# A decoder layer on one core: the next pair's bias add before the row scaling, first norms scaled on GpSimd, rotation ahead of the roots

### What is the reference?

```python
x = layernorm(x + attention(x))          # 16 heads of 16, rotary, causal softmax
x = layernorm(x + cross(x, ctx))         # two-way attention between x and ctx, and
                                         # gate * char2sub + (1 - gate) * sub2char
x = layernorm(x + ffn(x))                # rms norm, router over 16 experts, each expert
                                         # takes its top 512 of the 8192 tokens, gelu MLP
```

### Which lines change?

On VectorE the bias add of the next pair's queries and keys, and one add of cross values, move from the head of a pass to the end of the one before, between the second norm and the rms-normed rows; the first moments move one unit later, and router maximum and probabilities take both sequences of a pair in one instruction each. The scaling of the first norm goes from VectorE to GpSimd, behind the root. On GpSimd rotation and input split stand ahead of the first root, and the first gate step behind the second rotation. The context load is issued ahead of one input load.

```diff
 @block.sync, body(i)
                 load_x(sp, i + 2, 0)
-                load_x(sp, i + 2, 1)
                 if exists(i - 1):
                     need(sp, xscores_done, G * (i - 1))
                     sp.dma_start(cT_raw[:], d["cT"][:, :, bass.ts(back, GT)]).then_inc(cT_loaded, 16)
+                load_x(sp, i + 2, 1)
                 spread(i + 1, 0)
...
 @block.gpsimd, norm1_root(g, j)
-                pool.tensor_tensor(rstd1[:, j], rstd1[:, j], minus_half[:], ALU.pow).then_inc(rstd1_ready, 1)
+                pool.tensor_tensor(rstd1[:, j], rstd1[:, j], minus_half[:], ALU.pow).then_inc(rstd1_made, 1)
+                need(pool, kept, g)
+                need(pool, x1T_done, g)
+                need(pool, rstd1_made, n + 1)
+                hold_pool(pool, 1 + j)
+                pool.tensor_scalar(x1[:, j], pre1[:, j], mv1[:, j, 0:1], rstd1[:, j], ALU.subtract, ALU.mult).then_inc(x1_ready, 1)
...
 @block.gpsimd, body(i)
-                norm1_root(i - 1, 0)
                 rope_products_of(i + 1, 0)
                 rope_sums(i + 1, 0)
                 split_x(i + 1, 1)
+                norm1_root(i - 1, 0)
                 split_context(i - 1)
-                gate_ends(i - 2, 0)
                 norm1_root(i - 1, 1)
                 rope_products_of(i + 1, 1)
                 rope_sums(i + 1, 1)
+                gate_ends(i - 2, 0)
                 gate_ends(i - 2, 1)
...
 @block.vector (the function norm1 falls away)
-                need(dve, rstd1_ready, n - 1)
+                need(dve, x1_ready, n - 1)
...
+                dve.tensor_tensor(lg[:], bank[5][:, D:D + G * E].rearrange("p (j e) -> p j e", j=G), br[:].unsqueeze(1).to_broadcast(both),
+                                  ALU.add).then_inc(lg_step, 1)
+                need(dve, lg_step, g + 1)
+                dve.tensor_reduce(out=lmax[:], in_=lg[:], axis=AX_X, op=ALU.max, negate=True).then_inc(lmax_ready, 1)
...
+                dve.reciprocal(lrec[:], lsum[:]).then_inc(lrec_ready, 1)
+                need(dve, lrec_ready, g + 1)
+                dve.tensor_tensor(row[:, :, D:ROW], lexp[:], lrec[:].to_broadcast(both), ALU.mult)
+                dve.tensor_tensor(probs[:, bass.ts(g, G), :], lexp[:], lrec[:].to_broadcast(both), ALU.mult).then_inc(row_ready, 1)
...
 @block.vector, body(i)
-                    if s == 0:
-                        qk_out(i + 1, 0)
-                        values_out(i - 2, 0, 0)
                     if s == 2:
                         v_out(i, 1)
-                        for j in range(G):
-                            router_maximum(i - 3, j)
+                        router_maximum(i - 3)
...
                     if s == 0:
                         values_out(i - 2, 1, 0)
-                        norm1_stats(i - 1, 0)
                         cross_maxima(i - 2, 0)
                     if s == 1:
                         normalise_heads(i - 1, 1)
                         cross_maxima(i - 2, 1)
-                        norm1(i - 1, 0)
+                        norm1_stats(i - 1, 0)
...
                     if s == 4:
-                        for j in range(G):
-                            router_probs(i - 3, j)
+                        router_probs(i - 3)
                         v_out(i + 1, 0)
-                        norm1(i - 1, 1)
                         gate_out(i - 2, 0)
...
                         for j in range(G):
                             norm2(i - 2, j)
+                        values_out(i - 1, 0, 0)
+                        qk_out(i + 2, 0)
                         for j in range(G):
                             rms_norm(i - 2, j)
```

More of the change, by code:

```diff
@@ L110, in decoder_attention @@
         eps_col = sb("eps_col", [P, 1])
-        pool_pad = sb("pool_pad", [1, 1])
+        pool_pad = sb("pool_pad", [1, 1 + G])
         dve_pad = sb("dve_pad", [1, 1])
@@ L216, in decoder_attention @@
         pool1 = sem("pool1")
-        rstd1_ready = sem("rstd1_ready")
+        rstd1_made = sem("rstd1_made")
         x1_ready = sem("x1_ready")
@@ L274, in hold_dve, with hold_pool @@
             dve.memset(dve_pad[:], 0.0)
-        def hold_pool(pool):
-            pool.tensor_tensor(pool_pad[:], eps_col[0:1, :], eps_col[0:1, :], ALU.add)
+        def hold_pool(pool, place=0):
+            pool.tensor_tensor(pool_pad[:, place:place + 1], eps_col[0:1, :], eps_col[0:1, :], ALU.add)
         block = ctx.enter_context(nc.Block())
@@ L396, in body @@
                         n = G * (i - 3) + j
-                        need(sp, row_ready, n + 1)
+                        need(sp, row_ready, i - 2)
                         sp.dma_start(rows_dram[:, bass.ts(n, 1), :], row[:, j:j + 1, :]).then_inc(row_stored[j], 16)
@@ L602, in transpose_qk @@
                     need(pe, v_ready, G * g)
-                    need(pe, lg_step, G * (g - 3))
+                    need(pe, lg_step, g - 3)
                 else:
@@ L853, in router_T @@
                     return
-                need(pe, lg_step, G * (g + 1))
+                need(pe, lg_step, g + 1)
                 if exists(g + 4):
@@ L1066, in router_exponentials @@
                 n = G * g + j
-                need(act, row_ready, n - 1)
-                need(act, lmax_ready, n + 1)
+                need(act, row_ready, g)
+                need(act, lmax_ready, g + 1)
                 act.activation(lexp[:, j], lg[:, j], ACT.Exp, bias=lmax[:, j], accum_out=lsum[:, j]).then_inc(lexp_ready, 1)
@@ L1211, in norm1_stats @@
                 dve.bn_aggr(mv1[:, j], stats[:, 0]).then_inc(var1_ready, 1)
[L1213 to L1221, removed]
             def x1T_low(g):
@@ L1322, in rms_norm, with router_maximum @@
                 dve.scalar_tensor_tensor(row[:, j, 0:D], x2[:, j], rrms2[:, j], nw[:], ALU.mult, ALU.mult).then_inc(xn_ready, 1)
-            def router_maximum(g, j):
+            def router_maximum(g):
                 if not exists(g):
                     return
-                n = G * g + j
-                need(dve, lexp_ready, n - 1)
+                both = [P, G, E]
+                need(dve, lexp_ready, G * g)
                 need(dve, lgT_done, g)
                 need(dve, lg_done, G * (g + 1))
-                dve.tensor_tensor(lg[:, j], bank[5][:, D + j * E:D + (j + 1) * E], br[:], ALU.add).then_inc(lg_step, 1)
-                need(dve, lg_step, n + 1)
-                dve.tensor_reduce(out=lmax[:, j], in_=lg[:, j], axis=AX_X, op=ALU.max, negate=True).then_inc(lmax_ready, 1)
@@ L1335, in router_probs @@
-            def router_probs(g, j):
+                dve.tensor_tensor(lg[:], bank[5][:, D:D + G * E].rearrange("p (j e) -> p j e", j=G), br[:].unsqueeze(1).to_broadcast(both),
+                                  ALU.add).then_inc(lg_step, 1)
+                need(dve, lg_step, g + 1)
+                dve.tensor_reduce(out=lmax[:], in_=lg[:], axis=AX_X, op=ALU.max, negate=True).then_inc(lmax_ready, 1)
+            def router_probs(g):
                 if not exists(g):
                     return
[L1338 to L1343, removed]
+                both = [P, G, E]
+                need(dve, lexp_ready, G * (g + 1))
+                dve.reciprocal(lrec[:], lsum[:]).then_inc(lrec_ready, 1)
+                need(dve, lrec_ready, g + 1)
+                dve.tensor_tensor(row[:, :, D:ROW], lexp[:], lrec[:].to_broadcast(both), ALU.mult)
+                dve.tensor_tensor(probs[:, bass.ts(g, G), :], lexp[:], lrec[:].to_broadcast(both), ALU.mult).then_inc(row_ready, 1)
```

### Where does the old version spend its time?

How to read it: one execution, slowest core, us unless ns; L and a number is a source line. 1 busy time by engine, 2 the same in 40 slices (tenths; PEclk the granted TensorE clock), 3 DMA queues, 4 the chain that set the end, 5 groups by cost and what they waited for, 6 DMA issues and landing times. The chain is left out here.

```text
span 1806.1 us, 42605 instructions
## 1 busy us (share of the span) xinstructions
PE 1560.4 (86%) x12826; PEld 1393.9 (77%) x12826; DVE 1415.0 (78%) x3454; ACT 958.3 (53%) x2610; POOL 1070.7 (59%) x1467
## 2 busy tenths in 40 slices
PE   5899999999999999999999999743559999999860
PEld 4788988888888888888888888633448888888750
DVE  4688888888888888888888887668858777777745
ACT  2566657666666666666666666300334334334417
POOL 4566666656766666665666663300078888888743
PEclk9999999999999999999999999968779999999985
DMA  5424333443333433333343342010045544544438
GB/s 184 134 87 128 115 108 114 116 122 105 121 117 97 126 113 112 109 117 124 95 129 113 104 117 74 31 35 0 4 141 140 135 117 125 133 134 121 111 53 343
DMA packets 152994, 203.22 MB, mean 113 GB/s; under 512 B 27936, under 2 KB 130208, under 8 KB 147184
## 3 DMA queue, kind: packets, MB, share of 16 engines
q1 hardware_dynamic: 136880, 176.88, 31.2%
q0 software_dynamic: 14336, 17.35, 5.7%
q10 hardware_dynamic: 1728, 8.39, 1.1%
HBM read 134.28 MB, written 68.26 MB: 112 GB/s over the span
## 5 line engine op out<-in xcount | busy, mean ns | idle before, releaser
L937 ACT ACTIVATE probs_a<-bank,nmax 128x128 f32<-128x128 f32 x1024 | 298.5, 400 | 13.8 <-DVE nmax L1167 11.4
L1940 PE MATMUL cbank<-xeT,w 128*128 128x512 f32 x768 | 200.7, 421 | 25.1 <-ACT h_full L2005 22.3
L2005 ACT ACTIVATE h_full<-cbank,b 128x512 f32<-128x512 f32 x128 | 88.3, 690 | 243.3 <-PE cbank L1940 188.5
L1940 PEld LDWEIGHTS cbank<-xeT,w 128*128 128x128 f32 x768 | 153.2, 203 | 67.4 <-ACT h_full L2005 28.1
L1957 PE MATMUL cbank<-w,h 128*128 128x256 f32 x1536 | 184.2, 280 | 0.6 <-DVE h L2057 0.6
L1957 PEld LDWEIGHTS cbank<-w,h 128*128 128x128 f32 x1536 | 181.1, 188 | 1.8 <-DVE h L2057 1.0
L1167 DVE TENSOR_REDUCE nmax<-bank 128x4 f32<-128x512 f32 x256 | 174.4, 681 | 7.6 <-PE bank L626 6.2
L641 PE MATMUL bank<-ident,probs_a 128*128 128x128 f32 x1024 | 153.7, 273 | 0.8 <-ACT probs_T L947 0.7
L626 PE MATMUL bank<-kstack,qstack 128*128 128x256 f32 x512 | 150.6, 375 | 0.0
L641 PEld LDWEIGHTS bank<-ident,probs_a 128*128 128x128 f32 x1024 | 122.2, 141 | 13.5 <-ACT probs_T L947 1.2
L1892 POOL DMA_INDIRECT x_rows<-y,scatter_rows x64 | 106.3, 1662 | 24.7 <-issue 16.7
(11 more groups left out here) (259 smaller groups left out, 4430.0 us busy)
## 6 DMA issues: line engine op xcount, KB each, us to landing
qk_halves<-qkT SPq DMA_DIRECT2D x64, 512.0 KB, 3.0
w_raw<-in_w SPq DMA_DIRECT2D x32, 1024.0 KB, 4.9
qstack<-qk_halves SPq DMA_DIRECT2D x192, 128.0 KB, 2.8
kstack<-qk_halves SPq DMA_DIRECT2D x384, 64.0 KB, 2.8
normed_rows<-row SPq DMA_DIRECT2D x64, 136.0 KB, 1.9
xT_raw<-in_xT SPq DMA_DIRECT2D x64, 128.0 KB, 2.4
xb<-in_x SPq DMA_DIRECT2D x32, 256.0 KB, 2.7
cT_raw<-in_cT SPq DMA_DIRECT2D x32, 256.0 KB, 3.3
```

The source lines that it names most:

```text
L937: last = act.activation(probs_a[:, t, h], bank[t % 2][:, h * T:(h + 1) * T], ACT.Exp, bias=nmax[:, UNITS * j + t, h:h + 1])
L1940: last = pe.matmul(bank[m % 2][:], w1[:, k, a, c, m * P:(m + 1) * P], xeT[:, b, c, :], start=(s == 0 and c == 0), stop=(s == 2 and c == DC ...
L2005: act.activation(h_full[:, m % 2], bank[m % 2][:], ACT.Gelu, bias=b1[:, k, m:m + 1]).then_inc(gelu_ready, 1)
```

### What were the times without the change?

| | |
|---|---|
| median of 3 runs | 1810.06 us (1809.41 to 1818.85) |
| profiled execution, its own time | 1808.07 us |
| its span | 1806.1 us |
| granted TensorE clock, mean of the span | 0.95 |
| TensorE busy | 1560.4 us (86%) |
| VectorE busy | 1415.0 us (78%) |
| GpSimd busy | 1070.7 us (59%) |
| ScalarE busy | 958.3 us (53%) |

### Faster or slower?

New time over old: 0.9886, so faster.

| | before | changed |
|---|---|---|
| median | 1811.11 us (4 runs) | 1793.39 us (4 runs, 1782.31 to 1798.95) |
| ratio | | 0.9886, 95% interval 0.985 to 0.9922 |
| profiled execution / its span | 1808.07 / 1806.1 us | 1798.95 / 1797.2 us |
| TensorE, VectorE, GpSimd busy | 1560.4, 1415.0, 1070.7 us | 1569.9, 1376.0, 1162.8 us |
| mean granted clock | 0.95 | 0.942 |

The account below looks back on a forecast made before the run. TensorE was taken to bound the pair loop; 0.6 + 0.4 - 0.15 us left over gave about 0.85 us per pair, over 32 pairs 27 us, so 1783 us, with a range of 1771 to 1800 us.

Parts of the forecast that it names:

- TensorE sets the pace: Pair loop: TensorE busy 291.13 of 300 us, so at most its 8.87 us idle can be given back.
- The first term: Transpose of normed rows waits 0.6 us a pair for VectorE's bias add, which moves into VectorE's 0.97 us idle time.
- left over: Transpose of the normed rows: TensorE still waits 0.1 us or nothing after the change; the sum subtracts 0.15 us per pair.
- The second term: Transpose of rotated queries waits 0.4 us for GpSimd; falls away as the rotation no longer stands behind the root.
- The sum: Pair loop: 0.6 + 0.4 - 0.15 left over, about 0.85 us per pair, 32 pairs, so 27 us.
- the rest adds nothing: Moved scalings, merged router steps, earlier context load: none of these ends last, GpSimd's added work fits its idle time; 0 us.
- The count of passes: Pair loop: the saving of about 0.85 us was counted for 32 pairs.
- The way to a slower time: Later first moments keep the bank from weighing of values; TensorE stands 1.5 us per pair, about 1831 us; slower: chance 0.04.

### Why was the prediction right, and which of its terms were not?

**What made the kernel faster** is the place of VectorE's bias add of the next pair's queries and keys. It stood behind the two normed rows, whose scale from GpSimd kept VectorE idle for 0.97 us, while TensorE waited for it; now it fills that idle time. (One add of cross values, 0.41 us, moved with it and wasn't tried apart; TensorE waited for the bias add.) With this move alone in the kernel before, a pass of the loop took 34.11 us (34.82 before, 34.15 with the whole change) and the time was 0.9894 of the time before (0.9824 to 0.9964), where the whole change has 0.9886 (0.985 to 0.9922). With this move taken out of the change, a pass took 35.01 us and nothing of the gain was left (1.0017, 0.9987 to 1.0047).

**That TensorE sets the pace** of the loop was right: it went from 291.1 to 298.5 busy us in 300, and its idle time fell from 0.95 to 0.16 us a pass.

**The first term, 0.6 us a pass for the bias add,** was right in its mechanism and too small: with the 0.15 us set down as left over it came to 0.45 us, and it measured 0.72 us.

**The second term, 0.4 us a pass for the rotation ahead of the root,** is the step that failed. The wait of the transposed queries for GpSimd "falls away altogether", as forecast, but it was worth nothing. Mean time from the start of one group of TensorE's products to the start of the next, 20 passes, in us:

```
from the start of                      before  bias add alone  whole change
cross values (rows are next)            1.55        0.83          0.83
heads transposed (rotation is next)     0.77        0.63          0.22
cross attention weighed, first          0.87        0.87          1.04
probabilities transposed, behind it     0.44        0.44          0.49
cross probabilities, 2nd (mixed next)   0.23        0.37          0.55
cross probabilities, 1st, to mixed      4.20        4.20          4.20
whole pass                             34.84       34.11         34.15
```

The first line is the bias add's wait: 0.72 us of the 0.73 us by which the first two columns' passes differ. The second line is the rotation's: with it gone 0.41 us are saved against the bias add alone. The next three lines give back 0.17 + 0.05 + 0.18 = 0.40 us. The line below them says why: from the transposes of the first cross probabilities to those of the mixed output of cross attention, which hold the rotation's transposes between them, TensorE needed 4.20 us with the wait and without it. ScalarE sets that length. It starts when the first cross probabilities are transposed and works without a pause until the mixed output is there, 3.61 us in every pass of these three kernels. One pass before, then one changed:

```profile
724.13 0.38 ACT L1024 ACTIVATE xprobs_T<-bank 128x256 f32<-128x256 f32 x1 [2.78 <-PE bank L795]
...
726.84 0.90 ACT L1037 ACTIVATE shared<-bank,xrec 128x256 f32<-128x256 f32 x2
```

```profile
714.01 0.38 ACT L1029 ACTIVATE xprobs_T<-bank 128x256 f32<-128x256 f32 x1 [3.66 <-PE bank L800]
...
716.72 0.90 ACT L1042 ACTIVATE shared<-bank,xrec 128x256 f32<-128x256 f32 x2
```

TensorE, no longer held by the rotation, comes earlier to the steps between and waits there for ScalarE: in the changed kernel its weight loads wait 0.3 us a pass for the probabilities and 0.4 us for the mixed output, its products 0.2 us more for the latter.

```profile
PEld bank L819 <- ACT shared L1042: 3.6, 9, 0.4
...
PEld bank L646 <- ACT probs_a L942: 2.7, 9, 0.3
```

This stretch doesn't hang on the context load, the router or GpSimd's scalings: with only the two moves of order (bias add and rotation) put into the kernel before, the rotation's wait is gone too and the stretch still takes 4.20 us. One wait had hidden the next. The sum took 0.4 us for a wait without asking what ends right behind it.

**That the rest adds nothing** was right in the sum and wrong in the reason. GpSimd's added work does fit its idle time, but where GpSimd's work stands sets how long some of VectorE's instructions take: a normed row took 0.47 us with GpSimd idle and 1.50 us beside its product with the cosines. With the first norm's scalings back on VectorE a pass took 34.79 us. VectorE's list being longer was not the cause: it was busy 28.9 us a pass in both kernels. But GpSimd started the rotation 0.65 us behind the start of the rows, where the changed kernel has 1.38 us; so it met the second row, and the two rows took 2.40 instead of 1.70 us. Holding the rotation until the rows were done brought the pass to 33.97 us, with the scalings still on VectorE. With only the two moves of order put into the kernel before, a pass took 35.84 us, since the rotations ran beside rows and probabilities (3.7 us for a pair's probabilities instead of 1.7). So the rotation ahead of the root did harm there, without what came with it in the change.

**The count of passes** was too high: 26 passes gained 17.4 us, the first three and the drain nothing, where the sum took 32. The three sizes together: 27 us forecast, 17.2 us at the loop's end. The forecast of 1783 us was 10 us too low; that the measured 1793.4 us lies in its range is owed to the bias add.

**Behind the loop** 7.5 us were lost again in the profiled execution, as the search for the tokens ran at a mean granted clock of 0.68 instead of 0.87 (a mean between the levels of 1.2 and 2.4 GHz), with 314 instead of 219 ns for the median product. That is no part of the change: one and the same kernel (the bias add alone) had 0.68 and 148.7 us for this stage in one execution, 0.84 and 142.6 us in another. The runs of the changed kernel spread with the clock as well: 1782.3 us at a mean of 0.953, 1798.9 us at 0.94. What sets the clock behind the loop stays open.

**The way to a slower time** that the prediction named, first moments that hold a bank from the weighing of values, didn't occur: TensorE shows no wait there.

### What carries over to other kernels?

When an engine sits idle for a scale, look for work in its list that already could run and that a busier engine waits for; moving two adds gave all that this change gave. A wait on the bounding engine is worth its length only if the next one isn't already due behind it: look which engine works without a pause through the stretch around it, and put the rival moves in one at a time. Before giving GpSimd work or moving it earlier, look at which VectorE instructions will run beside it; holding GpSimd back for 1 us made a pass of one of these kernels 0.82 us shorter.

### What did the runs show of the hardware?

VectorE's normed rows of 128x256, which have two SBUF inputs, were held up by the GpSimd instruction beside them. They took 0.47 us with GpSimd idle, 0.51 to 0.99 us beside GpSimd's bias add, and 1.50 us beside its product with the cosines, ending 0.28 or 0.29 us behind the GpSimd instruction that they met. The Trainium skill, "SBUF — State Buffer", section "Who interferes with whom", says that a VectorE instruction with two SBUF inputs contends with a GpSimd instruction that reads SBUF; the trace agrees, by these three durations. The probabilities, scalings with one SBUF input, grew too: 1.05 us on average beside the rotation in the kernel with both orders, 0.50 us in the kernel before.

The merging of the router's probabilities into one instruction for two sequences didn't shorten them in the changed kernel: 1.85 + 0.18 us a pair, against 2 x (0.345 + 0.504) = 1.7 us before. In one pass it started at 722.50 us, as GpSimd was busy with the two products of the rotation, and ended at 724.35 us, when the second of them was done (724.29 us). In the kernel with the scalings back on VectorE, where it met only one of these products, it took 0.68 + 0.18 us.

The scaling of a first norm (128x256) took 1.22 us on GpSimd. On VectorE it took 0.93 us on average in the kernel before, where both of a pair ran beside the rotation (1.26 and 0.60 us), and 0.43 us in the two kernels that took it back from GpSimd.
